# Two layers of a graph network: larger batches of norm statistics, and half a mask made on GpSimd

## The chip, the cores and the metric

The kernel runs on one core of a Trainium2 chip. Each engine runs its own instructions in order: TensorE (PE, its weight loads PEld), VectorE (DVE), ScalarE (ACT), GpSimd (POOL) and SyncE (SP), which here issues the plain DMAs. GpSimd issues the gathers. The metric is the device time of one execution, in microseconds. Shown is the median of three runs.

## The reference

There are 100000 nodes with 128 features, and 50000 edges sorted by their end node `dst`. The first layer has attention over the edges of a node, the second sums messages over them:

```python
h = jnp.maximum(_layernorm(x, axis=-1), 0.0)
# first layer
triple = jnp.concatenate([h[src], h[dst], relation_embedding[edge_type]], axis=1)
c = triple @ W1 + b1
b = jax.nn.leaky_relu(c @ w2, 0.01)
ex = jnp.exp(b - seg_max[dst])
alpha = ex / denom[dst]
x = x + jax.nn.leaky_relu(jax.ops.segment_sum(c * alpha[:, None], dst, num_segments=n), 0.01)
# second layer
h = jnp.maximum(_layernorm(x, axis=-1), 0.0)
agg = jax.ops.segment_sum(h[src], dst, num_segments=n_nodes)
x = x + jnp.where((deg > 0)[:, None], agg, h)
```

Everything is fp32. `_layernorm` is (x - mean) / sqrt(var + 1e-5) without weights.

## The kernel before

**Stages.** A first block builds tables from the edge lists (0 to about 50 us). Then come the first layer (261 units of 384 nodes and 256 edge places) and the second layer (98 units of 1024 nodes, that is eight groups of 128), in one block, so that each engine has one long list of instructions. The loops are unrolled; what stands behind what on an engine is set by the order of the calls in its own step loop, and engines meet only through semaphores.

**Layer 1.** Step `s` of every engine's loop touches several units at once: statistics of units far ahead, normalisation of unit `s + 2`, transposes of `s + 1`, messages of `s`, sums of `s - 15`. The rows of the edges' source nodes are gathered by GpSimd into `xe` (16 slots).

**Layer 2.** For unit `u`: SyncE loads its 1024 own rows; `gather2(u)` on GpSimd issues 5 gathers of 128 rows for an even unit and 4 for an odd one (L1122), from the rows that layer 1 stored, into one of 8 slots (`XE2`), six in `xe` and two in `xn`. Its wait, `wait(pool, L2.y, u - XE2 + 1)`, says that the matmuls of unit `u - 8` are done. Then VectorE takes the statistics of own and gathered rows (`stats2`, L1223), and batch by batch of units turns them into factors: `var` (L1231), a logarithm and an exponential on ScalarE (L1513, L1515), and a refinement in small steps (`tiny`, `rstd`, `nbias`, L1242 to L1257). ScalarE normalises each tile (`norm2`, L1544 own rows, L1549 gathered rows). VectorE writes 0/1 masks (`select2`, L1344): for each tile of 128 edges and each group of 128 nodes that it may touch, a column block of 128 that is 1 where the edge ends in that node. For a unit that is 14 blocks of 128, written in five pieces of 256, 384, 384, 512 and 256 columns in an order that depends on the unit's parity. TensorE (`aggregate2`) sums own rows (L1645) and mask times gathered rows (L1655) in PSUM, VectorE adds the result (`add2`, L1458), and SyncE stores it.

**Batches.** `cut` makes a list of batches of units for each layer, `LNB` and `LNB2`. `statistics_steps` says in which step of VectorE's loop a unit's statistics are taken: those of batch (lo, hi) are spread over the steps after the batch before, and end in step lo - 4. The factors are computed around the next step's add and masks. In layer 2 the batches are 1, 1, 2, then 2 each (`LB2 = 2`), and six of one unit at the end.

**Order on VectorE in layer 2.** Step `s` is: first piece of the factors, `add2(s - 1)`, second piece, `select2(s + 2)`, the other pieces, `stats2(s)`, `variances`. On GpSimd there is only `gather2(u)` for one `u` after another.

The lines that the change touches:

Of the kernel before, what the change touches and what calls it, by code (L numbers as in the profile page):

```python
# [465 lines left out]
LB2 = 2  # L466
XE2 = 8
XS2 = 14
FIRST = (4, 2)
# [19 lines left out]
def gnn_two_layers(nc, x, src_e, dst_e, typ_e, rel, w1, b1, w2, out):  # L489
# [35 lines left out]
    with ctx:  # L525
# [363 lines left out]
        with nc.If(flag == 0), ExitStack() as ctx2:  # L889
# [17 lines left out]
            L1, L2 = Layer(1), Layer(2)  # L907
            turns, s_own = sem("turns"), sem("own")
# [17 lines left out]
            LNB, SMB = cut((2, 2, 4, 4, 4, 4) + 29 * (LB,) + (4, 2, 2, 1), LB), cut((), SB_)  # L926
            LN_OF, SM_OF = by_unit(LNB), by_unit(SMB)
            LNB2 = cut((1, 1, 2) + 44 * (LB2,) + 6 * (1,), LB2, NU2)
# [171 lines left out]

            @block.gpsimd
            def _(pool):
# [23 lines left out]

                def window2(k):
                    if k == 0:
                        pool.wait_ge(k_borders, 2)
                    else:  # L1130
                        pool.wait_ge(k_rows2, k)
                    nc.gpsimd.indirect_dma_start(out=win2.rearrange("p c t -> p (c t)"), out_offset=None, in_=tab_d,
                                                 in_offset=bass.IndirectOffsetOnAxis(ap=at2[:, k:k + 1].bitcast(u32), axis=0)
                                                 ).then_inc(k_win2, 16)
# [11 lines left out]
                pool.wait_ge(k_tables2, ROUNDS)  # L1146
                for u in range(NU2):
                    gather2(u)

# [14 lines left out]
            def _(dve):  # L1164
# [172 lines left out]
                def select2(u):  # L1337
                    if not valid2(u):
                        return
                    wait(dve, L2.y, u - 2)  # L1340
                    at, to = 0, sel2_of(u)
                    for k, first, n, c in spans2(u):
                        j, n = NP2 * k + u // 2, n * P
                        last = v.tensor_scalar(to[:, at:at + n], row2[:, c * P:c * P + n], plc2[:, j:j + 1], None, ALU.is_equal)  # L1344
                        at += n
                    last.then_inc(L2.sel, 1)
# [245 lines left out]
            def _(pe):  # L1592
# [47 lines left out]
                def aggregate2(u):  # L1640
# [10 lines left out]
                    for i, (k, first, n, c) in enumerate(spans):  # L1651
                        rows_ = shared2[:, u // 2 % 2, :] if k == UT - 1 else edge2[:, u % 3, k % UT, :]
                        for g in range(first, first + n):
                            if g < groups2(u):
                                last = mm(y[:, g // half, g % half * D:(g % half + 1) * D], sel2_of(u)[:, at:at + P], rows_,  # L1655
                                          start=False, stop=ends[g] == i, skip_group_check=True)
                            at += P
# [99 lines left out]
```

## Time and profile before

| | |
|---|---|
| median of 3 runs | 1651.57 us (1649.11 to 1654.17) |
| the profiled execution's own time | 1651.57 us |
| its span, first to last instruction | 1647.5 us |
| busy: TensorE / VectorE / ScalarE / GpSimd | 89% / 91% / 82% / 71% |
| mean granted TensorE clock | 0.982 of full speed |
| chain that ended last | TensorE 54%, GpSimd 16%, VectorE 11%, issue 7% |
| gathers of layer 2 (L1122) | 332 + 108 |

The span is what the trace covers; the device time has 4.1 us more around it. Busy shares are means over three stages with different limits: layer 1 ends at about 1036 us, layer 2 takes the rest. Idle time put down to "issue" is time in which an engine waited for nothing that the profile shows. Register and semaphore instructions are not counted as busy.

### The profile page before, as it was taken

To read this page: it belongs to the slowest core of one execution; us is meant where nothing else is said; L and a number is where in the kernel's file an instruction comes from. 1 tells how busy PE (TensorE), PEld (TensorE's weight loads), DVE (VectorE), ACT (ScalarE), POOL (GpSimd) and SP (SyncE) were. 2 spreads that over 40 slices of the span, in tenths; PEclk is the share of its full clock that TensorE was granted. 3 is DMA by queue.
4 is the path that set the end of the run, shared out by engine and by line. 5 is a ranking of instruction groups with operands and counts; after the bars stand their busy time and mean duration, and the time that the engine had idled before them with its cause. 6 is when DMAs were issued, how large, how long until landed. Compare 5 with 4: busy or idle time off the path is not lost.

```text
span 1647.5 us, 35235 instructions
## 1 busy us (share of the span) xinstructions
PE 1463.0 (89%) x12139; PEld 1318.7 (80%) x12139; DVE 1495.2 (91%) x4210; ACT 1344.6 (82%) x3528; POOL 1169.8 (71%) x994
## 2 busy tenths in 40 slices
PE   1589999999999999999999997288889888888887
PEld 0489999999999999999999997266667666666665
DVE  6669999999999999999999988589999998999996
ACT  0579898898989988898898884378888888888886
POOL 5678878778867878778888600677777777777771
PEclk9999999999999999999999999599999999999999
DMA  3565766666666666666656555378888888888863
GB/s 96 162 169 145 190 184 171 172 167 179 173 185 182 170 170 171 181 187 181 188 162 177 151 166 156 98 192 227 220 227 220 221 218 221 223 226 224 219 174 109
DMA packets 469370, 298.82 MB, mean 181 GB/s; under 512 B 35662, under 2 KB 438084, under 8 KB 469190
## 3 DMA queue, kind: packets, MB, share of 16 engines
q1 hardware_dynamic: 433942, 243.28, 53.5%
q0 software_dynamic: 35248, 53.28, 12.8%
q8 instruction: 95, 1.56, 0.4%
q14 instruction: 85, 0.70, 0.1%
HBM read 203.78 MB, written 104.34 MB: 187 GB/s over the span
## 4 chain that ended last, share of the span: by engine, by line
PE 54%; POOL 16%; DVE 11%; issue 7%; ACT 4%; DMA 4%; SPq 1%; POOLq 0%; DVEq 0%
POOL xe L1122 12%; PE c_p L1618 7%; PE c_p L1619 6%; PE t_p L1604 6%; PE c_p L1621 5%; POOL xn L1122 4%; DVE st L1223 3%; PE t_p L1601 3%; PE t_p L1606 3%; PE y_p L1634 3%; PE y_p L1636 3%; PE t_p L1605 3%; PE y_p L1637 3%; PE y_p L1635 3%; ACT cs L1544 2%
## 5 line engine op out<-in xcount | busy, mean ns | idle before, releaser
L1112 POOL DMA_INDIRECT xe<-in_x,idx_t x516 | 687.2, 1332 | 201.1 <-issue 149.2
L1122 POOL DMA_INDIRECT xe<-x_d,idx x332 | 335.9, 1012 | 133.9 <-issue 131.8
L1527 ACT ACTIVATE an<-xn,nbias,rstd 128x128 f32<-128x128 f32 x783 | 326.6, 482 | 3.1 <-DVE nbias L1257 3.1
L1223 DVE BATCH_NORM_STATS2 st<-xn 128x6 f32<-128x256 f32 x843 | 310.4, 414 | 11.5 <-DMA xn<-x_d,idx 6.1
L1544 ACT ACTIVATE cs<-xn,nbias,rstd 128x128 f32<-128x128 f32 x782 | 310.2, 479 | 0.0
L1530 ACT ACTIVATE ae<-xe,nbias,rstd 128x128 f32<-128x128 f32 x522 | 226.2, 482 | 0.0
L1618 PE MATMUL c_p<-w1a,th 128*128 128x129 f32 x1044 | 216.1, 289 | 0.0
L1619 PE MATMUL c_p<-w1b,th 128*128 128x129 f32 x1044 | 202.8, 276 | 0.0
L1333 DVE TENSOR_SCALAR sel<-row,plc_t,alpha 128x256 f32<-128x256 bf16 x522 | 193.8, 411 | 3.4
L1223 DVE BATCH_NORM_STATS2 st<-xe 128x6 f32<-128x256 f32 x446 | 174.3, 412 | 24.3 <-DMA xe<-x_d,idx 24.3
L1562 ACT ACTIVATE cs<-c_p 128x258 f32<-128x258 f32 x261 | 100.4, 385 | 95.4 <-PE c_p L1623 93.4
L1621 PE MATMUL c_p<-relk,ot 128*128 128x129 bf16 x1566 | 177.0, 222 | 0.0
L1604 PE MATMUL t_p<-selT,an 128*128 128x256 f32 x522 | 159.0, 387 | 7.0 <-DVE selT L1310 7.0
L1619 PEld LDWEIGHTS c_p<-w1b,th 128*128 128x128 f32 x1044 | 159.5, 193 | 0.0
L1618 PEld LDWEIGHTS c_p<-w1a,th 128*128 128x128 f32 x1044 | 158.8, 192 | 0.0
L1556 ACT ACTIVATE th<-t_p 128x512 f32<-128x512 f32 x261 | 150.6, 577 | 5.4 <-PE t_p L1606 5.3
L1568 ACT ACTIVATE lr<-y_p 128x390 f32<-128x390 f32 x261 | 125.3, 480 | 20.2 <-PE y_p L1637 20.0
L1621 PEld LDWEIGHTS c_p<-relk,ot 128*128 128x128 bf16 x1566 | 133.6, 99 | 6.8
L1122 POOL DMA_INDIRECT xn<-x_d,idx x108 | 109.7, 1015 | 32.9 <-issue 31.7
L1450 DVE TENSOR_TENSOR xn<-xn,lr 128x768 f32<-128x768 f32 x131 | 124.2, 948 | 0.0
L1549 ACT ACTIVATE cs<-xe,nbias,rstd 128x128 f32<-128x128 f32 x295 | 120.5, 479 | 3.9 <-DVE xn L1458 3.9
L1440 DVE SCALAR_TENSOR_TENSOR lr<-lr 128x768 f32<-128x768 f32 x131 | 122.6, 936 | 0.4 <-ACT lr L1568 0.3
(207 smaller groups left out, 3568.5 us busy)
## 6 DMA issues: line engine op xcount, KB each, us to landing
xn<-in_x SPq DMA_DIRECT2D x130, 384.0 KB, 6.0
x_d<-xn SPq DMA_DIRECT2D x130, 384.0 KB, 7.0
xn<-x_d SPq DMA_DIRECT2D x194, 256.0 KB, 4.5
out<-xn SPq DMA_DIRECT2D x194, 256.0 KB, 2.9
plr<-place_d SPq DMA_DIRECT2D x65, 256.0 KB
tyr<-types_d SPq DMA_DIRECT2D x65, 256.0 KB
xe<-in_x,idx_t POOLq DMA_INDIRECT x522, 3.3
xe<-x_d,idx POOLq DMA_INDIRECT x332
```

Of the source, the lines that this page charges most:

```text
L1112: nc.gpsimd.indirect_dma_start(out=xe_of(u)[:, e, :], out_offset=None, in_=x, in_offset=bass.IndirectOffsetOnAxis(ap=idx_t[:, j:j + 1], ax ...
L1122: nc.gpsimd.indirect_dma_start(out=xe2_of(u)[:, k, :], out_offset=None, in_=x1_d, in_offset=bass.IndirectOffsetOnAxis(ap=idx2[:, j:j + 1], ...
L1223: return v.bn_stats(st[:, j % 2, c:c + 2, :].rearrange("p c t -> p (c t)"), rows_.rearrange("p r d -> p d r"))
L1333: last = v.tensor_scalar(sel[:, u % 4, e, :], row[:, :], plc_t[:, j:j + 1], alpha[:, k % 2, UE * at + e:UE * at + e + 1], ALU.is_equal, AL ...
L1527: a(an[:, u % 2, i, :], xs_of(u)[:, i, :], ACT.Relu, bias=nbias[:, j % 2, c:c + 1], scale=rstd[:, j % 2, c:c + 1])
L1530: last = a(ae[:, u % 2, e, :], xe_of(u)[:, e, :], ACT.Relu, bias=nbias[:, j % 2, c:c + 1], scale=rstd[:, j % 2, c:c + 1])
L1544: a(own2_[:, u % 3, g, :], xs2_of(u)[:, g, :], ACT.Relu, bias=nbias[:, j % 2, c:c + 1], scale=rstd[:, j % 2, c:c + 1])
L1556: a(th[:, u % 2, :], t_p[:, u % 2, :], ACT.Copy).then_inc(s_ev, 1)
L1604: mm(to[:, SLOTS:2 * SLOTS], an[:, u % 2, 1, :], one[:, P:3 * P], start=True, stop=False, skip_group_check=True)
L1618: mm(to, th[:, u % 2, e * P:(e + 1) * P], w1a[:, :], start=True, stop=False)
L1619: mm(to, th[:, u % 2, SLOTS + e * P:SLOTS + (e + 1) * P], w1b[:, :], start=False, stop=False)
L1621: mm(to, ot[:, u // QU % 2, 0, edges], relk[:, part_, :], start=False, stop=False)
```

## The change

Three edits. The batches of layer 2 become 1, 1, 2, then thirty of 3, then 2, 1, 1 (before: 44 were planned of 2, with single units at the end). The fifth and sixth batch of layer 1, 4 and 4 units, become one of 8. And the last block of a unit's masks is written in two halves into a tile of its own, `last2` (8 slots in `selT`, which layer 2 doesn't use otherwise): columns 0 to 63 by VectorE, columns 64 to 127 by GpSimd, which does so behind the gathers of the same unit, for 97 of the 98 units. TensorE waits for GpSimd's half (`s_last2`) before the matmuls that use the block.

```diff
-LB2 = 2
+LB2 = 3
+HERE = 64
...
-            LNB, SMB = cut((2, 2, 4, 4, 4, 4) + 29 * (LB,) + (4, 2, 2, 1), LB), cut((), SB_)
+            LNB, SMB = cut((2, 2, 4, 4) + 30 * (LB,) + (4, 2, 2, 1), LB), cut((), SB_)
...
-            LNB2 = cut((1, 1, 2) + 44 * (LB2,) + 6 * (1,), LB2, NU2)
+            LNB2 = cut((1, 1, 2) + 30 * (LB2,) + (2, 1, 1), LB2, NU2)
...
+            last2 = selT[:, :, :, :, :].rearrange("p u e h s -> p (u e h) s")[:, 0:XE2, :]
...
+                def select_last2(u):
+                    if u == NU2 - 1:
+                        return
+                    k, first, n, c = spans2(u)[-1]
+                    j = NP2 * k + u // 2
+                    nc.gpsimd.tensor_scalar(last2[:, u % XE2, HERE:P], row2[:, (c + n - 1) * P + HERE:(c + n) * P], plc2[:, j:j + 1], None, ALU.is_equal
+                                            ).then_inc(s_last2, 1)
+
...
+                pool.wait_ge(k_row2, 1)
                 for u in range(NU2):
                     gather2(u)
+                    select_last2(u)
...
-                    for k, first, n, c in spans2(u):
+                    for i, (k, first, n, c) in enumerate(spans2(u)):
+                        if i == UT - 1:
+                            n -= 1
                         j, n = NP2 * k + u // 2, n * P
                         last = v.tensor_scalar(to[:, at:at + n], row2[:, c * P:c * P + n], plc2[:, j:j + 1], None, ALU.is_equal)
+                        if i == UT - 1:
+                            last = v.tensor_scalar(last2[:, u % XE2, 0:HERE], row2[:, c * P + n:c * P + n + HERE], plc2[:, j:j + 1], None,
+                                                   ALU.is_equal)
...
+                            one = sel2_of(u)[:, at:at + P]
+                            if i == UT - 1 and g == first + n - 1:
+                                pe.wait_ge(s_last2, u + 1)
+                                one = last2[:, u % XE2, :]
                             if g < groups2(u):
-                                last = mm(y[:, g // half, g % half * D:(g % half + 1) * D], sel2_of(u)[:, at:at + P], rows_,
+                                last = mm(y[:, g // half, g % half * D:(g % half + 1) * D], one, rows_,
```

On GpSimd, in the middle of layer 2, three units stand like this before (`xe` and `xn` are the slots, `y_2` the semaphore of the matmuls eight units back):

```order
L1122 DMA xe<-x_d,idx 128x128 [waits y_2]
L1122 DMA xe<-x_d,idx 128x128 x4
L1122 DMA xe<-x_d,idx 128x128 [waits y_2]
L1122 DMA xe<-x_d,idx 128x128 x3
L1122 DMA xn<-x_d,idx 128x128 [waits y_2]
L1122 DMA xn<-x_d,idx 128x128 x4
```

and like this with the change (L1126 is the gather, L1136 the mask; `selT` is the memory of `last2`, `th` that of the row of numbers):

```order
L1126 DMA xe<-x_d,idx 128x128 [waits y_2]
L1126 DMA xe<-x_d,idx 128x128 x4
L1136 TENSOR_SCALAR selT<-th,plc 128x64
L1126 DMA xe<-x_d,idx 128x128 [waits y_2]
L1126 DMA xe<-x_d,idx 128x128 x3
L1136 TENSOR_SCALAR selT<-th,plc 128x64
L1126 DMA xn<-x_d,idx 128x128 [waits y_2]
L1126 DMA xn<-x_d,idx 128x128 x4
L1136 TENSOR_SCALAR selT<-th,plc 128x64
```

Each unit has one instruction more on GpSimd, between its last gather and the first of the next unit. On VectorE, a step of layer 2 from its add to its statistics, before:

```order
L1458 TENSOR_TENSOR xn<-xn,c_p 128x1024
L1344 TENSOR_SCALAR cs<-th,plc 128x256
L1344 TENSOR_SCALAR cs<-th,plc 128x384 x2
L1344 TENSOR_SCALAR cs<-th,plc 128x512
L1344 TENSOR_SCALAR cs<-th,plc 128x256
L1223 BN_STATS st<-xn 128x6 x6
```

and with the change (L1477 is the add, L1360 the masks, L1362 the half block, L1237 the statistics):

```order
L1477 TENSOR_TENSOR xn<-xn,c_p 128x1024
L1360 TENSOR_SCALAR cs<-th,plc 128x256
L1360 TENSOR_SCALAR cs<-th,plc 128x384 x2
L1360 TENSOR_SCALAR cs<-th,plc 128x512
L1360 TENSOR_SCALAR cs<-th,plc 128x128
L1362 TENSOR_SCALAR selT<-th,plc 128x64
L1237 BN_STATS st<-xn 128x6 x4
```

The last piece of 256 columns has become one of 128 and one of 64. The numbers behind `st<-xn` differ only by the slot in which the unit's gathered rows lie (`xn` or `xe`). At the start of layer 1, VectorE's step 8 and the end of step 7, before (`ot`, `selT`, `sc` belong to other work of the step, L1231 closes the batch of units 12 to 15):

```order
L1223 BN_STATS st<-xn 128x6
L1223 BN_STATS st<-xe 128x6
L1310 TENSOR_SCALAR selT<-plr,col 128x4x128 x2
L1273 SCALAR_TENSOR_TENSOR sc<-cs 128x16
L1223 BN_STATS st<-xn 128x6 x2
L1223 BN_STATS st<-xe 128x6
L1231 TENSOR_SCALAR var<-st 128x40
```

and with the change (L1245 closes the batch of units 12 to 19):

```order
L1237 BN_STATS st<-xn 128x6
L1237 BN_STATS st<-xe 128x6
L1237 BN_STATS st<-xn 128x6 x2
L1237 BN_STATS st<-xe 128x6
L1324 TENSOR_SCALAR selT<-plr,col 128x4x128 x2
L1287 SCALAR_TENSOR_TENSOR sc<-cs 128x16
L1237 BN_STATS st<-xn 128x6
L1237 BN_STATS st<-xe 128x6
L1237 BN_STATS st<-xn 128x6 x2
L1237 BN_STATS st<-xe 128x6
L1245 TENSOR_SCALAR var<-st 128x42
```

Steps 5 to 8 now take the statistics of two units each, and steps 9 to 16 those of one unit each.

## Rows read from the trace of the kernel before

**Rows 1.** The page, busy us of each engine, share of the span, instructions.

```profile
PE 1463.0 (89%) x12139; PEld 1318.7 (80%) x12139; DVE 1495.2 (91%) x4210; ACT 1344.6 (82%) x3528; POOL 1169.8 (71%) x994
```

**Rows 2.** Stages, layer 2: stretch and length, busy us per engine, clock, DMA, GB/s.

```profile
1300.00:1500.00 200.00, 171.50 (x1082) 134.47 (x1081) 184.09 (x523) 171.29 (x458) 153.79 (x152) 0.99 0.83 222
```

**Rows 3.** Groups on GpSimd, 1300 to 1500: busy us, mean ns, idle before, releaser.

```profile
L1122 POOL DMA_INDIRECT xe<-x_d,idx x114 | 115.3, 1011 | 34.7 <-issue 34.4 <-PE t_p L1655 0.3
L1122 POOL DMA_INDIRECT xn<-x_d,idx x38 | 39.0, 1026 | 11.6 <-issue 11.3 <-PE y_p L1655 0.3
```

**Rows 4.** Waits, 1036 to 1615: us in total, times, longest.

```profile
POOL xe L1122 <- issue: 131.8, 325, 33.1
...
DVE tiny L1242 <- ACT rstd L1515: 29.1, 50, 1.2
...
DVE st L1223 <- DMA xe<-x_d,idx: 24.3, 14, 8.7
...
POOL xe L1122 <- PE t_p L1655: 0.9, 3, 0.3
```

**Rows 5.** Timeline of GpSimd, first gathers and last of layer 2: start, us, what.

```profile
1035.91 1.01 POOL L1122 DMA_INDIRECT xe<-x_d,idx  x1 [33.07 <-issue]
1037.22 1.00 POOL L1122 DMA_INDIRECT xe<-x_d,idx  x1 [0.30 <-issue]
...
1614.20 1.00 POOL L1122 DMA_INDIRECT xe<-x_d,idx  x1 [0.30 <-issue]
```

**Rows 6.** Chain that ended last, 1360 to 1396: start, us, what.

```profile
1366.59 4.92 DMA xn<-x_d,idx
1371.51 0.02 issue
1371.53 0.04 DVE st L1223
```

**Rows 7.** Timeline of GpSimd at the very start.

```profile
1.33 0.29 POOL L721 TENSOR_SCALAR_AFFINE_SELECT ident<-ident 128x128 f32<-128x128 f32 x1 [0.17 <-POOL ident L720]
...
3.07 0.21 POOL L731 MEMSET cs<- 128x64 f32 x1
3.15 3.53 POOL L732 MEMSET xe<- 128x4096 f32 x1
```

**Rows 8.** Timeline of VectorE over two steps of layer 2.

```profile
1380.11 1.73 DVE L1344 TENSOR_SCALAR cs<-th,plc 128x256 f32<-128x256 f32 x5
...
1383.87 0.19 DVE L1231 TENSOR_SCALAR var<-st 128x40 f32<-128x40 f32 x1
...
1384.75 1.22 DVE L1458 TENSOR_TENSOR xn<-xn,c_p 128x1024 f32<-128x1024 f32 x1
...
1387.59 0.20 DVE L1250 SCALAR_TENSOR_TENSOR rstd<-tiny,rstd 128x40 f32<-128x40 f32 x1
...
1388.15 1.41 DVE L1223 BATCH_NORM_STATS2 st<-xn 128x6 f32<-128x256 f32 x4
...
1390.48 1.21 DVE L1458 TENSOR_TENSOR xn<-xn,t_p 128x1024 f32<-128x1024 f32 x1
```

**Rows 9.** Groups on VectorE by form, 1300 to 1500.

```profile
L1344 DVE TENSOR_SCALAR cs<-th,plc 128x256 f32<-128x256 f32 x44 | 15.5, 351 | 0.0
...
L1344 DVE TENSOR_SCALAR cs<-th,plc 128x512 f32<-128x512 f32 x22 | 11.0, 499 | 0.0
```

**Rows 10.** Start of layer 1: timeline of GpSimd and VectorE; the page's landing times.

```profile
93.26 1.00 POOL L1112 DMA_INDIRECT xe<-in_x,idx_t  x1 [0.30 <-issue]
...
95.76 0.42 DVE L1223 BATCH_NORM_STATS2 st<-xe 128x6 f32<-128x256 f32 x1
...
xe<-in_x,idx_t POOLq DMA_INDIRECT x522, 3.3
```

**Rows 11.** The end: timeline of GpSimd and ScalarE.

```profile
1603.63 1.16 POOL L1122 DMA_INDIRECT xn<-x_d,idx  x1 [0.30 <-issue]
...
1632.65 2.41 ACT L1544 ACTIVATE cs<-xn,nbias,rstd 128x128 f32<-128x128 f32 x6
```

More of the change, by code:

```diff
@@ L907, in gnn_two_layers @@
             L1, L2 = Layer(1), Layer(2)
+            s_last2 = sem("last2")
             turns, s_own = sem("turns"), sem("own")
```

## The prediction

> **What bounds the kernel now.** I read the busy shares first, then the stages, then who waits for whom, then single instructions. The busy shares [rows 1] name VectorE (91%) and leave GpSimd at 71%. That is misleading for the second layer, which is where nearly all of the change works. In a steady 200 us stretch of it [rows 2] VectorE is busy 184.1 us and GpSimd 153.8 us, but GpSimd's share counts only the 1.01 to 1.03 us in which a gather is made; behind each one stands a gap of 0.30 us [rows 3], 34.7 + 11.6 us of idle time for 152 gathers. 153.8 + 46.3 = 200.1 us: GpSimd has no free time. The waits say the same [rows 4]: GpSimd's idle time in the second layer is that gap, marked "issue"; where a gather stands behind a wait for a matmul (11 times in all, three of them in the row shown) it waits those same 0.3 us, so the slot it needs has been free for long. VectorE, though, waits 24.3 us for the gathers into one of their two buffers. The chain of waits through one of those places [rows 6] runs along GpSimd's gathers, through the 4.92 us in which the last one lands, into VectorE's statistics.
>
> So the second layer is as long as GpSimd needs for its 440 gathers. The first starts at 1035.91 and the last at 1614.20 [rows 5]: 578.3 us for 439 intervals, 1.317 us each. A unit has 5 gathers or 4 by turns, 4.5 in the mean, so the pace is 5.93 us a unit. VectorE alone would go a little faster: add to add, where it doesn't wait for a gather, is 1384.75 to 1390.48 [rows 8], 5.73 us. The two are only 3% apart, and the slower one is GpSimd.
>
> **The change part by part.**
>
> *The mask on GpSimd.* 97 of the 98 units get one more GpSimd instruction, 128x64, fp32 in and out, behind their gathers. It lies beside nothing on its own engine: GpSimd is in order and full. The trace has no such instruction among gathers. From below: in the start, a 128x64 memset begins at 3.07 and the next instruction at 3.15, 0.08 us later [rows 7], but it reads nothing and compares nothing. From above: the nearest instruction that reads and writes fp32 is the 128x128 select at 1.33, 0.29 us [rows 7]; with a second gap of 0.30 us, if every change between gather and mask costs one, that is 0.59 us. Half the columns speak for less than 0.29, a per-partition operand and the company of VectorE (below) for more. I take the nearest row as it stands, 0.30 us. Nothing below zero: an instruction more on a full queue can't give time back.
>
> What counts is how many masks stand in front of the last gather that is still waited for. That is unit 95's (see the end of layer 2, below): 95 masks, 95 x 0.30 = 28.5 us; 95 x 0.08 = 7.6 and 95 x 0.59 = 56 are the ends. The new wait of TensorE for the mask costs nothing: behind it are the unit's last one or two matmuls, but the mask is made right behind the unit's gathers, some 20 us ahead of the matmuls. GpSimd's added wait for the row of numbers is for an instruction of its own, made more than 30 us before.
>
> SBUF sharing: the gathers take 1.011 and 1.026 us in the mean among VectorE's work [rows 3], against 1.01 and 1.00 where they stand alone [rows 5], so they hardly notice it. The Trainium skill, "SBUF — State Buffer", section "Who interferes with whom", says that a two-port VectorE instruction and a GpSimd one exclude each other, the later blocking fully. If by it the mask had to wait out half of a select of 0.35 us [rows 9] in the 1.73 of 5.73 us in which selects run [rows 8], that would be 0.05 us a unit, 5 us in all, and 1685; it is not in my sum.
>
> *VectorE's part.* It writes 128 and 64 columns where it wrote 256. From the forms [rows 9], 256 more columns cost 0.148 us, 0.07 per 128. The five selects of a unit (1792 columns) take 1.73 us [rows 8], of which 14 x 0.07 = 1.0 is columns and 0.15 a piece is fixed. So 0.15 + 0.15 becomes 0.15 + 0.07 and 0.15 + 0.04: VectorE's mask work gets 0.1 us a unit longer, not shorter, and 64 columns on GpSimd save nothing.
>
> *Three units a batch.* The chain of a batch is var, two ScalarE steps, tiny, tiny, rstd, nbias. In rows 8 it takes 1384.75 - 1383.87 = 0.88 plus the start of var 0.1, then 0.13 for the second tiny, then 1388.15 - 1387.59 = 0.56: 1.67 us. Once in three units instead of two saves 1.67/6 = 0.28 us a unit. VectorE goes from 5.73 to 5.73 + 0.10 - 0.28 = 5.55 us. All of it is off the path, since the gathers come at 5.93 us or slower: it turns into VectorE waiting for gathers. ScalarE runs its two small steps less often, off the path too. Statistics are now made six units ahead of the add instead of five, so a unit's gathers are asked for one period earlier against the matmuls that free the slots. In the present kernel GpSimd never waits for a slot [rows 4]; from the gap between a unit's last matmul and the gather that reuses its slot, about 16 us, one period of 6 goes, and 10 us stay. GpSimd still never waits, and gets no gather faster.
>
> *The end of layer 2.* Unit 95's last gather is issued at 1603.63 [rows 11] and by the 4.92 us of rows 6 lands at 1608.6; the span ends at 1647.5, 39 us later. In the changed kernel VectorE waits for this gather in step 89 instead of 91, two steps behind, but the steps 90 and 92 have no statistics and only three batches end behind it instead of five. Behind the landing then come ScalarE's normalisation of units 92 (its edges only) to 97: about 4 us to the end of unit 92, then 93 to 96 at 4.6 to 5.1 us (23 to 24 us in all), the batch of 97 at about 25, its 3.6 us, then matmuls, add and store. These take 1647.5 - 1632.65 - 3.6 = 11.2 us now [rows 11], of which 1.5 us is standing behind the matmuls of 96, so 9.7. That is 38.5 us. I take -0.4, with 2 us either way. Gathers 96 and 97 come early enough.
>
> *The start of layer 1.* Units 12 to 19 form one batch. Its statistics must now have unit 19 by step 8: its last gather is issued at 93.26 and with the median of 3.3 us lands at 96.6 or a little later, while the last statistics of that step begin at 95.76 now [rows 10]. Some 1 to 2 us later, with TensorE full from then on, against one chain less and an even load in steps 13 to 16. I take +0.5, from -1 to +2. The layer's last batches are as before, and GpSimd starts layer 2 when its last rows are stored.
>
> **Sum.** 28.5 - 0.4 + 0.5 = 28.6 us on the profiled execution's 1651.57 (span 1647.5, 4.1 around it), which is the median of the three runs too: 1680.2 us.
>
> **Rivals.** (1) *The mask is nearly free*: it fits into the 0.30 us gap between two gathers. For it: small instructions of GpSimd follow one another within 0.08 us [rows 7]. Against it: 440 gathers with the same 0.30 us between them look like work of the engine itself. Then only +0.1 is left, 1652 us. The Trainium skill, "GPSIMD Engine Reference", section "Engine selection", calls one-input elementwise work on GpSimd roughly line rate; 64 columns at the 1.2 GHz it gives are 0.05 us, an estimate, and 95 of them 5 us, 1657. The trace's memset of 64 columns takes longer than that.
> (2) *VectorE is the bound, and the change is faster*: VectorE's busy 184.1 us [rows 2] and its waits for ScalarE, 29.1 us in 579 [rows 4] or 10 in 200, make 194 of 200 us, and if its pace set the layer, 0.18 us a unit would come back, 17.6 us, 1634. Against it: GpSimd's gathers show no wait for 578 us. It decides as soon as GpSimd's pace falls under VectorE's 5.73, that is gathers under 1.27 us with the mask free.
> (3) *The change of kind is dear*: a gather behind other work begins only after the engine has emptied. For it: nowhere in the trace does a gather stand directly behind another kind, so nothing excludes it. Against it: the other kinds follow one another without such a gap [rows 7]. At the length of one more gather, 1.0 us a unit, it is 95 us, 1747.
>
> **Chances.** The forecast's mechanism 0.82, rival 1 0.08, rival 2 0.04, rival 3 0.06. The likeliest gives 1680. Its range is from the low end, 1651.6 + 7.6 - 3 = 1656, to 1651.6 + 56 + 3 = 1711; outside lie most of the rivals, so 1657 to 1710. A measurement of this kernel tells 0.3%, 5 us, from no change. Faster has rival 2 and a trace of rival 1, 0.05; the same 0.08; slower 0.87.
>
> **What would show it.** In the profile after: GpSimd has a group of 97 masks, and the interval from the last gather of a unit to the first of the next grows from 1.30 by their price, 1.6 if I am right, while gathers inside a unit stay at 1.30. First to last gather takes about 607 us instead of 578. VectorE's share in the steady stretch falls from 92% to about 87% and its waits for gathers, 24.3 us in the row shown, rise to some 60 us. The end behind the last gather stays at 33 us within 2. I am wrong if GpSimd waits for matmuls, if VectorE does not wait, if a mask costs under 0.08, or if the gathers themselves change their pace.

## The result: 1709.3 us, 3.5% slower

The changed kernel takes 1709.26 us (median of 6 runs, 1706.94 to 1710.43), the kernel before 1650.99 us (6 runs, 1649.11 to 1654.17). The ratio is 1.035, with a 95% interval from 1.0339 to 1.0362. The forecast was 1680 us with a range of 1657 to 1710: the direction and the mechanism came out, but the loss is 58 us and not 29. One term of the sum, the price of a mask, was half of what it should have been, and the time lies inside the range by luck, as is shown below.

The profiled execution took 1711.97 us, its span is 1707.7 us, 60.2 us more than the 1647.5 of before. Its page gives the busy times (answering [rows 1]):

```profile
span 1707.7 us, 35232 instructions
PE 1488.0 (87%) x12139; PEld 1331.8 (78%) x12139; DVE 1496.2 (88%) x4200; ACT 1339.7 (78%) x3492; POOL 1234.7 (72%) x1091
```

VectorE is busy for the same time as before, to 1 us. GpSimd has 97 instructions and 64.9 us more, although its share of the span reads only 72%. The masks are 60.0 us of that, and layer 2's gathers have become 12.2 us longer in sum; layer 1's, which no mask touches, came out 7.7 us shorter in this execution. The steady stretch answers [rows 2], the groups on GpSimd in it [rows 3]:

```profile
1300.00:1500.00 200.00, 166.01 (x993) 127.93 (x993) 166.88 (x474) 151.76 (x401) 162.44 (x169) 0.92 0.75 203
```

```profile
L1126 POOL DMA_INDIRECT xe<-x_d,idx x108 | 112.5, 1042 | 28.5 <-issue 26.9 <-PE c_p L1678 0.6 <-PE y_p L1678 0.3
L1126 POOL DMA_INDIRECT xn<-x_d,idx x31 | 32.2, 1038 | 8.1 <-issue 7.7 <-PE t_p L1678 0.3
L1136 POOL TENSOR_SCALAR selT<-th,plc 128x64 f32<-128x64 f32 x30 | 18.5, 616 | 1.1
```

There are 139 gathers in the 200 us instead of 152, and 30 masks of 616 ns. Busy 162.4 us and idle 28.5 + 8.1 + 1.1 = 37.7 us fill GpSimd's 200 us, as before. VectorE has fallen from 184.1 to 166.9 us. Its waits, over the whole of layer 2, answer [rows 4]:

```profile
POOL xe L1126 <- issue: 117.9, 294, 34.4
...
DVE st L1237 <- DMA xe<-x_d,idx: 77.1, 35, 9.2
DVE st L1237 <- DMA xn<-x_d,idx: 23.7, 13, 4.0
DVE tiny L1256 <- ACT rstd L1534: 19.6, 34, 0.6
```

VectorE waits 77.1 us instead of 24.3 for the gathers into the one buffer, and 23.7 instead of 6.1 for those into the other. Where the 60 us are is read from the first and the last gather of layer 2 (against [rows 5]), and from unit 95's last gather, at 1663.93 (against [rows 11]):

```profile
1039.98 1.01 POOL L1126 DMA_INDIRECT xe<-x_d,idx  x1 [34.44 <-issue]
...
1663.93 1.22 POOL L1126 DMA_INDIRECT xn<-x_d,idx  x1 [0.30 <-issue]
1665.19 0.52 POOL L1136 TENSOR_SCALAR selT<-th,plc 128x64 f32<-128x64 f32 x1
...
1675.71 1.01 POOL L1126 DMA_INDIRECT xe<-x_d,idx  x1 [0.30 <-issue]
```

| Stretch | before, us | after, us | difference | forecast |
|---|---|---|---|---|
| up to the first gather of layer 2 | 1035.91 | 1039.98 | +4.1 | +0.5 (-1 to +2) |
| from there to unit 95's last gather, 95 masks | 567.72 | 623.95 | +56.2 | +28.5 (7.6 to 56) |
| from there to the end of the span | 43.9 | 43.8 | -0.1 | -0.4 |

56.2 / 95 = 0.59 us per mask. The same for all 97 up to the last gather: 635.73 - 578.29 = 57.4 us, again 0.59. These 57.4 us are 60.0 us of masks and 12.3 us by which the gathers became longer, less some 15 us of idle time, since the gaps beside a mask are shorter than the one that it replaces.

How a mask costs 0.59 us when it takes 0.46 and fills part of a gap of 0.30 is seen in GpSimd's timeline, first at a quiet place and then at a crowded one:

```profile
1396.46 1.11 POOL L1126 DMA_INDIRECT xn<-x_d,idx  x1 [0.30 <-issue]
1397.62 0.46 POOL L1136 TENSOR_SCALAR selT<-th,plc 128x64 f32<-128x64 f32 x1
1398.24 1.09 POOL L1126 DMA_INDIRECT xn<-x_d,idx  x1 [0.17 <-issue]
1399.64 1.00 POOL L1126 DMA_INDIRECT xn<-x_d,idx  x1 [0.31 <-issue]
...
1448.94 0.99 POOL L1126 DMA_INDIRECT xn<-x_d,idx  x1 [0.30 <-issue]
1449.96 0.95 POOL L1136 TENSOR_SCALAR selT<-th,plc 128x64 f32<-128x64 f32 x1
1450.89 1.28 POOL L1126 DMA_INDIRECT xn<-x_d,idx  x1
1452.49 1.00 POOL L1126 DMA_INDIRECT xn<-x_d,idx  x1 [0.31 <-issue]
```

At the quiet place the mask begins 0.05 us behind the gather's end, takes 0.46, and the next gather starts 0.17 us later: end of gather to start of gather is 0.67 us instead of 0.30, so +0.37. The gather behind the mask then takes 1.09 us instead of 1.00, +0.09 more. That makes 0.46. At the crowded place mask and gather both are longer. From the start of the gather ahead of the mask to the start of the second one behind it are 1452.49 - 1448.94 = 3.55 us instead of 2 x 1.30, so this mask costs 0.95. What runs on VectorE then are its own masks:

```profile
1449.81 1.60 DVE L1360 TENSOR_SCALAR cs<-th,plc 128x256 f32<-128x256 f32 x5
```

All 97 masks can be sorted by whether they overlap one of VectorE's masks. The same stretch of three gather starts takes 2.66 us in the mean in the kernel before. With a mask in it, it takes 3.09 us where the mask meets none of VectorE's (40 masks) and 3.33 where it does (57): 0.43 and 0.67 us more.

So there were two theories for the 0.59. **Own price**: fixed and per-column time of an instruction between gathers. **Sharing**: GpSimd's mask waits for VectorE's masks. And two rivals on the rest: that the batches of three are the cause and not the masks, or that the loss is the sum of both. The experiments separate them.

### The profile page after: what moved, and what is told of

Its sections match the earlier page's. It is cut to its first block, busy times and chain, and to the rows that moved or that the text cites. A ratio compares the mean times of both kernels' runs of the same rounds, so it can differ in the third digit from the quotient of the medians.

```text
span 1707.7 us, 35232 instructions
## 1 busy us (share of the span) xinstructions
PE 1488.0 (87%) x12139; PEld 1331.8 (78%) x12139; DVE 1496.2 (88%) x4200; ACT 1339.7 (78%) x3492; POOL 1234.7 (72%) x1091
## 4 chain that ended last, share of the span: by engine, by line
PE 52%; POOL 19%; DVE 9%; issue 8%; ACT 4%; DMA 3%; SPq 0%; POOLq 0%; DVEq 0%
POOL xe L1126 13%; PE c_p L1637 6%; PE c_p L1638 6%; PE t_p L1623 6%; PE c_p L1640 4%; POOL xn L1126 4%; PE t_p L1620 3%; PE y_p L1653 3%; PE t_p L1625 3%; PE y_p L1655 3%; PE y_p L1656 3%; PE y_p L1654 3%; PE t_p L1624 3%; POOL selT L1136 2%; ACT cs L1563 2%
## 5 line engine op out<-in xcount | busy, mean ns | idle before, releaser
L1116 POOL DMA_INDIRECT xe<-in_x,idx_t x516 | 679.5, 1317 | 211.9 <-issue 150.0
L1126 POOL DMA_INDIRECT xe<-x_d,idx x332 | 345.2, 1040 | 121.8 <-issue 118.2
L1237 DVE BATCH_NORM_STATS2 st<-xn 128x6 f32<-128x256 f32 x843 | 311.1, 414 | 34.8 <-DMA xn<-x_d,idx 23.7
L1237 DVE BATCH_NORM_STATS2 st<-xe 128x6 f32<-128x256 f32 x446 | 174.4, 412 | 77.2 <-DMA xe<-x_d,idx 77.1
L1664 PE MATMUL y_p<-cs,ident 128*128 128x512 f32 x132 | 93.0, 843 | 127.1 <-ACT cs L1568 84.7
L1664 PEld LDWEIGHTS y_p<-cs,ident 128*128 128x128 f32 x132 | 30.0, 252 | 156.6 <-ACT cs L1568 87.6
L1532 ACT ACTIVATE lnv<-var 128x42 f32<-128x42 f32 x74 | 17.4, 235 | 168.2 <-DVE var L1245 168.2
L1126 POOL DMA_INDIRECT xn<-x_d,idx x108 | 112.6, 1043 | 28.2 <-issue 26.9
```

The lines of the kernel that those rows point to most:

```text
L1116: nc.gpsimd.indirect_dma_start(out=xe_of(u)[:, e, :], out_offset=None, in_=x, in_offset=bass.IndirectOffsetOnAxis(ap=idx_t[:, j:j + 1], ax ...
L1126: nc.gpsimd.indirect_dma_start(out=xe2_of(u)[:, k, :], out_offset=None, in_=x1_d, in_offset=bass.IndirectOffsetOnAxis(ap=idx2[:, j:j + 1], ...
L1237: return v.bn_stats(st[:, j % 2, c:c + 2, :].rearrange("p c t -> p (c t)"), rows_.rearrange("p r d -> p d r"))
```

## The experiments

### The change in parts

**The mask alone.** Kernel before, with only GpSimd's half masks (and VectorE's shorter piece, TensorE's wait).

```diff
+                    select_last2(u)          # batches as before: LB2 = 2, LNB and LNB2 unchanged
```

> The mask split alone, with the batches of both layers as before. Theory A (GpSimd is the pace, and each of the 97 masks costs it 0.59 us): first gather to last gather 635 us as in the changed kernel, against 578 before; time 1651 + 57 = 1708 us, from 1704 to 1712. Theory B (the batches of three, which ask for gathers one unit earlier, carry part of the loss): well under 1700 us. VectorE, which still has 0.28 us a unit more of chain work, waits less for gathers than with threes, but still waits.

Measured: 1708.92 us against 1650.79, 1.0353 (1.0337 to 1.0368). First to last gather: 1035.63 to 1673.67, 638.0 us. The mask alone is as large a loss as the whole change. VectorE waits less for gathers than with threes, as expected: 56.8 + 12.7 = 69.5 us against 77.1 + 23.7. From first to last gather it is 59.8 us more than before, 0.62 a mask, slightly more than with the threes. The reason can be seen: without the threes 82 of the 97 masks overlap one of VectorE's, and all masks together take 63.3 us; with them it is 57, and 60.0 us.

**Threes in layer 2 alone.**

```diff
-LB2 = 2
+LB2 = 3
-            LNB2 = cut((1, 1, 2) + 44 * (LB2,) + 6 * (1,), LB2, NU2)
+            LNB2 = cut((1, 1, 2) + 30 * (LB2,) + (2, 1, 1), LB2, NU2)
```

> Layer 2 in batches of three alone, no mask on GpSimd, layer 1 as before. Theory A: GpSimd's pace stays 1.317 us a gather, 578 us from first to last, and the time is within 2 us of before (1651), although VectorE has less to do; its waits for gathers rise from 30 to about 60 us. Theory B: 5 us or more slower. A third theory, that VectorE sets the pace, expects 0.28 us x 98 = 27 us faster, 1624.

Measured: 1654.37 us, 1.0022 (1.0013 to 1.0031), 3.6 us more, a small loss between what theories A and B expected; the third theory, 1624 us, is out. VectorE's waits show that the threes do save it what was worked out:

```profile
DVE st L1223 <- DMA xe<-x_d,idx: 53.5, 21, 8.7
DVE tiny L1242 <- ACT rstd L1515: 21.6, 35, 1.4
DVE st L1223 <- DMA xn<-x_d,idx: 10.9, 6, 3.7
```

53.5 + 10.9 = 64.4 us against 24.3 + 6.1 = 30.4: 34.0 more. Take off the 5.6 us by which the gathers took longer from first to last (583.9 us instead of 578.3), and 28.4 / 98 = 0.29 us a unit are saved, where 0.28 was forecast. None of it reaches the end. What reaches it is that layer 2's gathers take 1024 to 1030 ns in the mean instead of 1012 to 1015. Sorting the 440 gathers by whether they overlap one of VectorE's masks tells where: those that don't take 0.996 us before and 0.997 with threes; those that do take 1.035 (183 of them) and 1.067 (179). As many gathers meet VectorE's masks, but each stretches more. Why more, no run takes apart; that stays open. The size is uncertain too: the profiled execution, 1657.23 us, was the slowest of the eleven, and the six profiles with batches of two and no mask scatter from 578.2 to 581.5 us between first and last gather.

The losses don't add up: 58.1 for the mask, 3.6 for the threes and 0.8 for layer 1 (below) make 62.5 us, and the change as a whole costs 58.3. Once the masks are there, the threes cost nothing more.

**The new grouping at the start of layer 1 alone.**

```diff
-            LNB, SMB = cut((2, 2, 4, 4, 4, 4) + 29 * (LB,) + (4, 2, 2, 1), LB), cut((), SB_)
+            LNB, SMB = cut((2, 2, 4, 4) + 30 * (LB,) + (4, 2, 2, 1), LB), cut((), SB_)
```

> The one batch of 8 at the start of layer 1 alone. In the profiles before and after, the first messages of unit 40 came 1.2 us later with it, and the first gather of layer 2 4.1 us later. Theory A1 (late gathers of units 16 to 19 hold the start, nothing else): 1 to 2 us slower. Theory A2 (the whole 4.1 us belongs to it): 4 us slower, 1655. The rest would then not be spread between runs.

Measured: 1651.59 us, 1.0004 (0.9995 to 1.0013). No change that can be measured, which agrees with the +0.5; that the whole 4.1 us belongs to it (theory A2) is out. Its first gather of layer 2 is at 1036.19.

**Threes, but with single units at the end as before.** Is the threes' loss in the last steps?

```diff
-            LNB2 = cut((1, 1, 2) + 30 * (LB2,) + (2, 1, 1), LB2, NU2)
+            LNB2 = cut((1, 1, 2) + 29 * (LB2,) + (2, 1, 1, 1, 1, 1), LB2, NU2)
```

> Layer 2 in batches of three with no mask on GpSimd, but the last units in batches of 2, 1, 1, 1, 1, 1. Theory A: GpSimd's last gather is issued as before, about 578 us after the first; VectorE reaches the end without arrears, so that only landing, statistics and chain, norm, matmuls, add and store of the last unit stand behind it: 20 to 27 us instead of 33, and the time is 1642 to 1649 us, 2 to 9 us faster. If the end is not bound by VectorE's arrears, no change.

Measured: 1658.88 us, 1.0044 (1.003 to 1.0057), a miss, and the wrong way. The end behind the last gather is 37.6 us, where the threes alone have 34.8 and the kernel before 33.3. Short batches don't free the end sooner; they lengthen it. That each of them pays the chain of small steps again fits this, but isn't separated here. It is used below.

### What a mask costs by itself

The next four all start from the changed kernel and are compared with the kernel before.

**Two masks behind every second unit** instead of one behind each: as many masks, half the changes of kind.

```diff
-                    select_last2(u)
+                    if u % 2 == 1:
+                        select_last2(u - 1)
+                        select_last2(u)
```

> The changed kernel with GpSimd's masks two at a time, behind the gathers of every odd unit (97 masks, 49 places instead of 97). Theory S (the price of 0.59 us is mostly a price of changing from gathers to a mask and back: the 0.17 us gap, the 0.05 ahead and the 0.12 us by which the next gather is longer): half of about 0.34 us a unit is saved, 16 us, first to last gather 619 us. Theory I (the price is that of each instruction): 635 us as in the changed kernel, and the time 1709.

Measured: 1701.86 us, 1.0304 (1.0287 to 1.0322). From first to last gather 626.7 us, 48.4 more than before against 57.4 with single masks. Halving the places saves 9 us of the 16 that theory S expected. At a quiet place of GpSimd's timeline:

```profile
1397.22 0.92 POOL L1136 TENSOR_SCALAR selT<-th,plc 128x64 f32<-128x64 f32 x2
1398.29 1.09 POOL L1126 DMA_INDIRECT xe<-x_d,idx  x1 [0.16 <-issue]
```

Two masks take 0.92 us, 2 x 0.46: they hardly overlap each other. With 0.04 us ahead and 0.16 behind in place of the 0.30, and 0.09 on the next gather, the pair costs 0.91 us here, twice the 0.46 of a single one. Sorted as before, from the start of the gather ahead to that of the second gather behind, a pair that meets none of VectorE's masks (24 of 48) takes 3.50 us. Behind an odd unit the kernel before takes 2.64, so it is 0.86 more or 0.43 a mask, as much as a single one. A pair that does (the other 24) takes 3.71, 0.54 a mask against 0.67. So at quiet places pairing saves next to nothing, and theory S doesn't hold: what a place costs on the next gather, 0.09 us, it regains in the gap. The 9 us are saved at the crowded places.

**Eight columns on GpSimd** instead of 64 (VectorE makes the other 120).

```diff
-HERE = 64
+HERE = 120
```

> The changed kernel with 8 columns on GpSimd instead of 64 (VectorE writes 120). If columns make the price (0.46 us in the quiet case for 64 of them), a mask falls to 0.1 us and the kernel comes to about 1670. If the price is fixed per instruction, at most 56 columns x 0.8 to 1.5 ns = 0.05 to 0.08 us a unit is saved, 5 to 8 us, and the time is 1701 to 1705.

Measured: 1693.37 us, 1.0249 (1.0232 to 1.0266), between the two forecasts; 42.0 us more from first to last gather than before, 0.43 us a mask. GpSimd's timeline:

```profile
1403.77 1.00 POOL L1126 DMA_INDIRECT xe<-x_d,idx  x1 [0.30 <-issue]
1404.81 0.31 POOL L1136 TENSOR_SCALAR selT<-th,plc 128x8 f32<-128x8 f32 x1
1405.29 1.09 POOL L1126 DMA_INDIRECT xe<-x_d,idx  x1 [0.17 <-issue]
```

0.46 - 0.31 = 0.15 us for 56 columns, 2.7 ns a column. An eighth of the columns leaves most of the price: from gather to gather it is 1405.29 - 1403.77 = 1.52 us instead of 1.30, +0.22, and +0.09 on the gather behind: at 8 columns 0.31 of the quiet 0.46 are left. The masks' mean of 506 ns, from 1300 to 1500, says that VectorE holds up a short mask too.

**VectorE's masks cut short**: from unit 8 on VectorE writes 2 columns of each piece (the rest of its masks is left out). Its half block of 64 columns and GpSimd's mask are untouched.

```diff
+                        m = n if u < XE2 else 2
-                        last = v.tensor_scalar(to[:, at:at + n], row2[:, c * P:c * P + n], plc2[:, j:j + 1], None, ALU.is_equal)
+                        last = v.tensor_scalar(to[:, at:at + m], row2[:, c * P:c * P + m], plc2[:, j:j + 1], None, ALU.is_equal)
```

> The changed kernel with VectorE's mask pieces of 128 to 512 columns cut to 2 columns from unit 8 on (the rest of each mask keeps old numbers, so the sums are not the reference's). Theory L (the mask's mean of 0.619 us against 0.46 us when quiet, and the gathers' 1.040 us, come from VectorE's wide fp32 selects holding what GpSimd needs): masks 0.46 to 0.50 us in the mean, gathers other than the first behind a mask 1.00 us, first to last gather about 0.11 us a unit + 0.017 x 440 shorter, 618 us. Without L: 635 us.

Measured: 1693.71 us, 1.0253 (1.0233 to 1.0274). First to last gather 619.4 us, 41.1 more than before, 0.42 us a mask. The groups on GpSimd, 1300 to 1500:

```profile
L1126 POOL DMA_INDIRECT xe<-x_d,idx x107 | 109.5, 1023 | 29.4 <-issue 29.1 <-PE y_p L1679 0.3
...
L1136 POOL TENSOR_SCALAR selT<-th,plc 128x64 f32<-128x64 f32 x31 | 14.7, 474 | 1.1
```

The masks take 474 ns in the mean instead of 616 and the gathers 1023 instead of 1042. With VectorE's masks nearly gone, the crowded places are gone: (57.4 - 41.1) / 97 = 0.17 us a mask was sharing. That counts the gathers' own stretching too, of which the kernel before has some; against the 0.46 read at the quiet place it is 0.13. In the other direction, the gathers that VectorE's masks stretch cost the kernel before 183 x (1.035 - 0.996) = 7.1 us; if this kernel is spared all of that, its own price of a mask is (41.1 + 7.1) / 97 = 0.50, an estimate and an upper end. Both theories hold a share: 0.42 to 0.50 us own price, 0.09 to 0.17 sharing. The sorted masks of the changed kernel say the same: 0.43 us where they meet none of VectorE's, and 57 x (0.67 - 0.43) / 97 = 0.14 for meeting them.

**A memset in the mask's place**: as many instructions in the same places, with 64 columns written and nothing read or compared (the mask's comparison is left out).

```diff
-                    nc.gpsimd.tensor_scalar(last2[:, u % XE2, HERE:P], row2[:, (c + n - 1) * P + HERE:(c + n) * P], plc2[:, j:j + 1], None, ALU.is_equal
-                                            ).then_inc(s_last2, 1)
+                    nc.gpsimd.memset(last2[:, u % XE2, HERE:P], 0.0).then_inc(s_last2, 1)
```

> The changed kernel with a 64-column memset of zeros on GpSimd in place of its half mask (so half a block of each mask is missing in the sums). It reads nothing. If reading and comparing make the price, it falls to the 0.08 us that the start of the program shows between a memset and the next instruction, 590 us from first to last gather, time about 1665. If most of it is the change from gathers to something else and back, 0.4 us a unit remain, 617 us, time 1690.

Measured: 1661.49 us, 1.0058 (1.0038 to 1.0078). First to last gather 586.5 us, 8.2 more than before and 2.6 more than threes alone.

```profile
1402.16 1.17 POOL L1126 DMA_INDIRECT xe<-x_d,idx  x1 [0.30 <-issue]
1403.33 0.17 POOL L1136 MEMSET selT<- 128x64 f32 x1
1403.66 1.00 POOL L1126 DMA_INDIRECT xe<-x_d,idx  x1 [0.16 <-issue]
```

GpSimd's timeline shows why. The memset fits into the gap: 0.17 + 0.16 = 0.33 us from the end of one gather to the start of the next instead of 0.30, and the gather behind it takes its usual 1.00. So there is no dear "change of kind": rival 3 falls, and for a memset even the lower bound of 0.08 was too high. The price belongs to the instruction that reads and compares. Which of the reading, the comparison or the operand per partition makes it, no run separates.

### Looking for a faster kernel

With the mask priced, two things remain that set the time: the pace of the gathers, and the stretches at both of their ends, before 1036 us and behind 1614 us.

**The add of layer 1's last pairs on GpSimd**, which is idle for 33 us there.

```diff
+                for i in range(BACK, PAIRS):          # BACK = 121
+                    pool.wait_ge(s_own, i + 1)
...
+                    nc.gpsimd.tensor_tensor(xs, xs, y[:, :, 0:D], ALU.add).then_inc(L1.x1, 1)
```

VectorE leaves these adds out, and ScalarE waits for GpSimd's before it overwrites what they read.

> The kernel before with one edit: in the last nine or so pairs of layer 1 the add of the layer's result onto the messages (128x768 fp32, 0.96 us on VectorE) is done by GpSimd, which has nothing to do from about 1003 us until the first gather of layer 2 at 1035.9 us. The gathers of layer 2 set the pace of that layer, so whatever makes the first of them start earlier comes off the time one for one. Theory A: VectorE is the bound of that stretch, a pair costs it about 3.2 us, and each add taken off it saves up to 0.9 us: the first gather of layer 2 starts 5 to 8 us earlier, near 1029, the 578 us behind it are unchanged, and the time is 1643 to 1647 us. Rival B: the same add is slower on GpSimd than VectorE's pace of a pair, over some 2.5 us, or the two engines hold each other up while both read and write SBUF: the first gather then starts at 1036 or later and the time is 1651 us or up to 10 us more.

Measured: 1654.14 us, 1.0021 (1.0012 to 1.003): slower. First gather at 1038.10. VectorE's groups from 1000 to 1036, first in this kernel, then in the kernel before:

```profile
L1341 DVE TENSOR_SCALAR sel<-row,plc_t,alpha 128x256 f32<-128x256 bf16 x26 | 18.2, 749 | 0.1
```

```profile
L1333 DVE TENSOR_SCALAR sel<-row,plc_t,alpha 128x256 f32<-128x256 bf16 x26 | 9.2, 405 | 0.1
...
L1450 DVE TENSOR_TENSOR xn<-xn,lr 128x768 f32<-128x768 f32 x8 | 7.7, 959 | 0.0
```

VectorE's eight adds, 7.7 us, are gone, but its 26 selects take 749 ns each instead of 405, 9.0 us more. One add on GpSimd, and VectorE's selects beside it, from the timelines of the two engines:

```profile
1016.74 1.84 POOL L1150 TENSOR_TENSOR xn<-xn,lr 128x768 f32<-128x768 f32 x1 [2.87 <-DVE lr L1448]
```

```profile
1016.65 2.73 DVE L1341 TENSOR_SCALAR sel<-row,plc_t,alpha 128x256 f32<-128x256 bf16 x4
```

GpSimd is quick enough, 1.84 us where rival B had 2.5, and idle for 2.87 us ahead of it. What hurts is the rival's other half: the two engines hold each other up. Four selects take 2.73 us where four times 0.405 would be 1.62. The last add ends at 1033.89 instead of 1030.32. The new waits are a smaller matter: from 995 to 1040 us ScalarE waits once for an add, 3.0 us, and VectorE once, 1.0 us, and 1.0 us for ScalarE. Rival B is right in its second mechanism and wrong in its first.

**Fewer single units at the end of layer 2.** Three kernels, each the kernel before with this line changed; six single units there become four, two and none.

```diff
-            LNB2 = cut((1, 1, 2) + 44 * (LB2,) + 6 * (1,), LB2, NU2)
+            LNB2 = cut((1, 1, 2) + 45 * (LB2,) + 4 * (1,), LB2, NU2)     # four
+            LNB2 = cut((1, 1, 2) + 46 * (LB2,) + 2 * (1,), LB2, NU2)     # two
+            LNB2 = cut((1, 1, 2) + 47 * (LB2,), LB2, NU2)                # none
```

> The kernel before with one edit: layer 2's batches of two run on until unit 95, with two single units behind them instead of the longer run of singles. Theory A: behind the last gather the end is a chain of VectorE, ScalarE and TensorE work, and a step of a single unit costs more per unit than half a step of two, so fewer singles shorten the 33.3 us behind the last gather by 0 to 3 us: 1648 to 1651 us for the 1651.6. Rival B: a merged batch begins only when its later unit's gathers have landed, 5.9 us after those of the earlier one, and what it saves in steps it loses in that wait: no change, or up to 3 us more. In both the gathers of layer 2 keep their 578 us from first to last within 2 us, as nothing on GpSimd is touched.

> The kernel before, with four single units at the end of layer 2 instead of six. Theory A, VectorE bounds the last 60 us and each merged pair takes a chain of 1.67 us, less what the merging costs, off it: about half of what the kernel with two singles gained over six, 1.2 to 1.5 us, 0.999. Rival B, only the very last merge (units 94 and 95) counts, since the earlier gain is lost in waiting for gathers: no change against six singles, 1.000.

> The kernel before, with layer 2's batches of two until the very end, so the last is of units 96 and 97 and no single is left (six singles in the kernel before; two left gave 0.9981). Theory A, every single that goes saves time: half a batch's chain of 1.67 us goes once more and the time falls a further 0.5 to 1.5 us, to 0.997. Rival B: the last batch now begins only when the statistics of unit 97 are made, behind those of 96, so unit 96's normalisation starts some 2 to 3 us later and with nothing but one unit's matmuls left to hide it, it stands on the path: 1 to 3 us more than with two singles, the time of before or a little above.

| Single units at the end | time, us | ratio, 95% interval | behind the last gather, us |
|---|---|---|---|
| six (before) | 1650.81 and 1651.4 | 1 | 33.3 |
| four | 1650.43 | 0.9994 (0.9983 to 1.0004) | 31.8 |
| two | 1648.06 | 0.9981 (0.9972 to 0.999) | 30.8 |
| none | 1649.29 | 0.9989 (0.9979 to 0.9998) | 29.9 |

The stretch behind the last gather (span less the last gather's start, in the one profiled execution of each) shortens with every pair that is merged, which speaks for the chain of small steps on VectorE. The time gains 2.8 us with two singles and 2.1 with none; the intervals overlap, so which of the two is better isn't told, and four are not told from six. The 3.4 us by which the end of the kernel without singles is shorter don't all come through: its gathers took 579.8 us from first to last, 1.5 more than before. Those of the kernel with four took 581.5. VectorE's waits for ScalarE inside those chains, from 1590 to 1650, first with no single:

```profile
DVE xn L1458 <- PE y_p L1655: 3.8, 1, 3.8
DVE xn L1458 <- PE c_p L1655: 2.5, 1, 2.5
DVE tiny L1242 <- ACT rstd L1515: 1.7, 3, 0.6
DVE xn L1458 <- PE t_p L1655: 1.1, 1, 1.1
```

and in the kernel before:

```profile
DVE tiny L1242 <- ACT rstd L1515: 4.0, 6, 1.2
DVE xn L1458 <- PE y_p L1655: 3.0, 1, 3.0
DVE xn L1458 <- PE c_p L1655: 2.5, 1, 2.5
```

The 2.3 us less in the chains are nearly matched by 1.9 us more of waiting for TensorE, 7.4 instead of 5.5 us. So that the chains are what shortens the end is argued, not shown. The expectations fared unevenly: the kernel with two singles came out as its theory A said, the one with none fell short of the further gain of its theory A, and the one with four can't be told from either of its theories.

Two singles has the lowest ratio of this study, 0.2% under the kernel before, less than the 0.3% that I set as the bound for the forecast, but told from no change by its 11 and 21 runs.

## Why the forecast came out as it did, step by step

- **What bounds layer 2: GpSimd's queue, not the busiest engine.** Right. 56.2 of the 60.2 us of the span are what GpSimd's queue grew by, and the 28 us that the threes alone saved VectorE came through as nothing. Rival 2 (1634 us) is out.
- **The price of a mask, 0.30 us.** This is the step that failed. It measured 0.59, the upper bound. I had taken the 128x128 affine select of the start [rows 7] as the mask's whole cost. Three things were missing. The mask with 64 columns takes 0.46 us and not 0.29, so that row was no ceiling for its length; even 8 columns take 0.31. Around it stand 0.05 and 0.17 us of idle time in place of the 0.30, and the gather behind is 0.09 longer. The remaining 0.13 us, 0.09 to 0.17 by the experiments, is sharing with VectorE. The upper bound, 0.29 + 0.30, came to the same 0.59 out of two wrong parts. That the time lay inside the range, at its very edge, is luck.
- **"Gathers inside a unit stay at 1.30".** Missed, and worth knowing: the interval from a unit's last gather to the next unit's first grew from 1.31 to 1.79 us in the mean, but the ones inside grew too, from 1.32 to 1.35. The gather that stands behind a mask takes 1.13 us in the mean; the first of a unit took 1.05 before. The interval across the mask alone would show only 0.48 us of the 0.59. The prediction had named a changed pace of the gathers as a sign of being wrong, and this much of it came.
- **SBUF sharing, 0.05 us a unit by estimate, not in the sum.** It should have been, and larger: 0.09 to 0.17. The masks that overlap one of VectorE's (57 of 97) take 0.72 us in the mean, the other 40 take 0.47. What I had wrong is how often they meet: the estimate had selects running in 30% of the time, but more than half of the masks met one, and the gather behind is held up as well. The Trainium skill, "SBUF — State Buffer", section "Who interferes with whom", says that a two-port VectorE instruction and a GpSimd one exclude each other and the later waits for all of the first. The direction agrees with the trace: the mask at 1449.96, which begins while VectorE writes its masks, takes 0.95 - 0.46 = 0.49 us longer than a quiet one. That a mask waits for the whole of one VectorE instruction is not shown here.
- **The gathers hardly notice VectorE.** True of the mean only, which is what was read. Sorted by overlap it is 1.035 us against 0.996 in the kernel before, and behind a mask 1.18 against 1.09.
- **The change of kind is dear (rival 3, 1747 us).** Refuted by the memset, 0.03 us.
- **The mask is nearly free (rival 1, 1652 us).** Refuted; it is true of a memset only. The Trainium skill, "GPSIMD Engine Reference", section "Engine selection", with its roughly line rate for one-input elementwise work, gave the estimate of 1657 us. The trace disagrees at this size: 64 columns at 2.7 ns are 0.17 us, three times that estimate's 0.05, and some 0.3 us stand beside them whatever the columns.
- **VectorE's mask work +0.1 us.** The 128x64 piece takes 259 ns in the mean, where 0.15 + 0.04 was forecast; VectorE's selects of 256 columns into `cs` take 363 ns in the changed kernel and 424 in the one with the mask alone, instead of 351. Summed over a unit's selects it is 0.24 us more and not 0.1. That the longer ones are the other side of the sharing fits, but no run shows it by itself. It is all off the path.
- **Threes save 0.28 us a unit off the path.** Right in size (0.29) and place. That they cost nothing on GpSimd was not: alone they made the kernel 3.6 us slower, with gathers that stretch.
- **TensorE's wait for the mask and the slots: nothing.** Right. GpSimd's waits for matmuls are the 0.3 us ones of before.
- **VectorE's share about 87%, waits about 60 us.** 83% and 77.1; both follow from the pace, 6.52 us a unit instead of 6.23.
- **The end, -0.4 us.** -0.1. The parts of the working, 25 + 3.6 + 9.7, make 38.3 and not 38.5 us, which changes nothing.
- **The start, +0.5 us.** +4.1 in the profiled execution, but the part alone measured +0.8 us in its median, from -0.8 to +2.1. The first gather of layer 2 starts between 1032.8 and 1036.1 us in the seven profiles of kernels with nothing changed ahead of it, so one profile scatters by more than the term; the five that have the new grouping, the threes and GpSimd's added instruction together have 1037.8 to 1040.0, and where the 2 us or more between the two groups come from stays open.

## What to carry to other kernels

When a queue of indirect DMAs sets the pace, its engine can be full although its busy share is low (here 71% of the span, 77% of the steady stretch), and an instruction added to it can cost its length, what is left of the gaps around it and a slower successor: price it by a run with the instruction in its place, not by the nearest row of another stretch. Work taken off another engine was worth nothing here, as that queue stayed as long; and before two engines share a load, ask whether the one's instructions stretch the other's in SBUF. The last steps of a pipeline have their own bound: there merging batches helped a little, where in the steady stretch it did not.

## What the hardware showed that I had not expected

- A GpSimd tensor_scalar, fp32 with a per-partition operand, between indirect gathers takes 0.31 us for 8 columns and 0.46 us for 64 at a quiet place, and the next gather takes 1.09 instead of 1.00 us. A 64-column memset takes 0.17 us, and the gather behind it 1.00.
- The 0.30 us between two gathers leaves room: a memset of 0.17 us fits into it for 0.03 us in all.
- Sharing between VectorE and GpSimd goes both ways: VectorE's 256-column selects from bf16 go from 405 to 749 ns in the mean beside GpSimd's adds of 768 columns. Gathers notice it less, 1.035 us instead of 0.996 beside VectorE's masks.
- TensorE's granted clock in the steady stretch was 0.92 after against 0.99 [rows 2]. It does not set the pace: the threes alone have 0.93 there and yet 151 gathers in the 200 us, against the 152 of before:

```profile
1300.00:1500.00 200.00, 174.78 (x1058) 136.11 (x1059) 177.19 (x486) 166.58 (x442) 154.29 (x151) 0.93 0.82 220
```
